# A fused cross-attention and feed-forward layer on one core: a new order around the second norm, and a last batch split by halves of the heads

### Which function is being tuned?

```python
def layer(x, ctx, mask, g_xattn, g_ffn, Wq, bq, Wo, bo, W, s_in, s_k, bias):
    q = heads(layernorm(x) @ Wq.T + bq)            # 16 heads of 16
    k = v = heads(ctx @ Wq.T + bq)
    scores = where(mask == 0, -1e9, q @ k.T / 4)
    att = merge(softmax(scores) @ v)
    x = x + tanh(g_xattn) * (att @ Wo.T + bo)
    u = layernorm(x).astype(bf16)
    y = (fp8(u / s_in) @ fp8(W / s_k)) * (s_in * s_k)
    return x + tanh(g_ffn) * (y.astype(bf16) + bias)
```

### What does the change do?

In the loop: on TensorE, `u_transpose(t)` goes ahead of `scores_by_query(f, 0)`, `weigh_values(c, 1)` ahead of `scores_by_query(f, 2)`, and `scores_by_query(f, 3)` ahead of `ffn(t, 1)`. On ScalarE the copies of a half go together, the first two ahead of `u_quantise(t)`, the other two ahead of `y_scale(t, 0)`. On VectorE `q_float(f, 1)` goes ahead of `first_stats(h)`, `reciprocals(c)` ahead of `residual(r, 0)`, and `residual(r, 1)` with its statistics ahead of the two `output(t)`. On GpSimd `second_deviation(t)` goes ahead of `add_output_bias(i)`. The denominators of the two heads of a pair lie in alternate rows, so that two stores take them out instead of four.

Behind the loop: the values and denominators of each half of the heads get PSUM banks of their own, and the denominator's copy (now on VectorE), transpose, reciprocal and spread are done for one half at a time. The output projection and feed-forward of batch 6 write two banks each instead of `rear_ps` alone. The queues of all engines have a new order.

```diff
-        den = sb("den", [P, S])
+        den = [sb(f"den{m}", [P, S]) for m in range(HALVES)]
-        rden = sb("rden", [P, TILES * H])
+        rden = [sb(f"rden{m}", [P, TILES * H // 2]) for m in range(HALVES)]
-        last_den = front_ps[:, :]
-        last_rden, last_wo = ((score[s][:, 0:S], score[s][:, S:2 * S]) for s in range(2))
+        last_pv = pv_ps[:, :], score[0][:, 0:S]
+        last_den = den_ps[:, :], score[0][:, S:2 * S]
+        last_dent = front_ps[:, :], score[1][:, 0:S]
+        last_rden = den_ps[:, :], score[1][:, S:2 * S]
+        last_wo = score[0][:, 0:S], score[0][:, S:2 * S]
-        last_ut, last_ffn = (pv_ps[:, :].bitcast(BF16), rear_b), (den_ps[:, :], front_ps[:, :])
+        last_ut = score_b[:, 0:2 * S], score_b[:, 2 * S:4 * S]
+        last_ffn = score[0][:, 0:S], score[0][:, S:2 * S]
+        wo_dst = [(rear_ps[:, :], rear_ps[:, :])] * (B - 2) + [(front_ps[:, :], pv_ps[:, :])]
+        ut_dst = [rear_b] * (B - 2) + [front_b]
+        ffn_dst = [(rear_ps[:, :], rear_ps[:, :])] * (B - 2) + [(pv_ps[:, :], den_ps[:, :])]
...
                     values_with_ones(f)
                 else:
                     last_block_values()
+                weighed_copy(c, 0, 0)
+                weighed_copy(c, 0, 1)
                 if has(t):
                     u_quantise(t)
-                weighed_copy(c, 0, 0)
-                weighed_copy(c, 0, 1)
                 if has(g):
                     zt_copy(g, 0)
+                weighed_copy(c, 1, 0)
+                weighed_copy(c, 1, 1)
                 if has(t):
                     y_scale(t, 0)
-                weighed_copy(c, 1, 0)
                 if has(g):
                     zt_copy(g, 1)
                 if has(t):
                     y_scale(t, 1)
-                weighed_copy(c, 1, 1)
...
+                q_float(f, 1)
                 if has(h):
                     first_stats(h)
-                q_float(f, 1)
...
                 split_max(f)
+                reciprocals(c)
                 if has(r):
                     residual(r, 0)
                     second_stats(r, 0)
-                reciprocals(c)
                 if has(t):
                     add_bias(t, 0)
                     add_bias(t, 1)
                 if has(g):
                     q_float(g, 0)
+                if has(r):
+                    residual(r, 1)
+                    second_stats(r, 1)
                 if has(t):
                     output(t, 0)
                     output(t, 1)
-                if has(r):
-                    residual(r, 1)
-                    second_stats(r, 1)
...
                 v_transpose(f)
-                scores_by_query(f, 0)
                 if has(t):
                     u_transpose(t)
+                scores_by_query(f, 0)
                 if has(g):
                     z_transpose(g, 0)
                 scores_by_query(f, 1)
+                weigh_values(c, 1)
                 scores_by_query(f, 2)
                 if has(t):
                     ffn(t, 0)
-                weigh_values(c, 1)
                 if has(g):
                     z_transpose(g, 1)
+                scores_by_query(f, 3)
                 if has(t):
                     ffn(t, 1)
-                scores_by_query(f, 3)
...
             scores_by_key(B - 1, 0)
+            scores_by_key(B - 1, 1)
+            last_weigh_values(0)
+            last_weigh_values(1)
+            last_weigh_values(2)
             u_transpose(t)
-            last_weigh_values(0)
-            scores_by_key(B - 1, 1)
-            last_weigh_values(1)
+            last_weigh_values(3)
+            last_den_transpose(0)
             ffn(t, 0)
+            last_den_transpose(1)
+            last_rden_transpose(0)
             ffn(t, 1)
-            last_weigh_values(2)
-            last_weigh_values(3)
             out_project(r, 0)
-            last_den_transpose()
+            last_rden_transpose(1)
             out_project(r, 1)
-            last_rden_transpose(0)
-            last_rden_transpose(1)
             last_out_project(0)
             last_out_project(1)
             u_transpose(r)
             ffn(r, 0)
             ffn(r, 1)
             last_u_transpose(0)
+            last_ffn_project(0)
             last_u_transpose(1)
-            last_ffn_project(0)
             last_ffn_project(1)
```

More of the change, by code:

```diff
@@ L49, in constants @@
     own_head = ((row[:, None] // DK) % 4 == np.arange(4)[None, :]).astype(np.float32)
[L50 to L53, removed]
+    den = np.zeros((P, 2, DK), np.float32)
+    for hh in range(2):
+        den[hh * KEYS:(hh + 1) * KEYS, hh, :] = 1.0
     own_in_pair = ((row[:, None] // DK) % 2 == np.arange(2)[None, :]).astype(np.float32)
     own_key_half = (row[:, None] // KEYS == np.arange(2)[None, :]).astype(np.float32)
-    f32 = np.concatenate([ident, own_head, own_key_half, den.reshape(P, 64), own_in_pair], 1)
+    f32 = np.concatenate([ident, own_head, own_key_half, den.reshape(P, 32), own_in_pair], 1)
     key_ident = np.tile(np.eye(KEYS, dtype=np.float32), (2, 2))
@@ L88, in sem @@
             return ctx.enter_context(nc.semaphore(name))
-        widths = (P, HPR, 2, 64, 2)
+        widths = (P, HPR, 2, 32, 2)
         cf = sb("cf", [P, sum(widths)])
@@ L94, in build @@
             cf[:, sum(widths[:n]):sum(widths[:n + 1])] for n in range(len(widths)))
-        den_w = den_w.rearrange("p (m c) -> p m c", m=2)
         cb = sb("cb", [P, 4 * P], BF16)
@@ L171, in build @@
         rear_b = rear_ps[:, :].bitcast(BF16)
-        last_den = front_ps[:, :]
-        last_rden, last_wo = ((score[s][:, 0:S], score[s][:, S:2 * S]) for s in range(2))
-        last_att = qf[0]
-        last_ut, last_ffn = (pv_ps[:, :].bitcast(BF16), rear_b), (den_ps[:, :], front_ps[:, :])
+        last_pv = pv_ps[:, :], score[0][:, 0:S]
[3 more added lines that the diff above has]
+        last_wo = score[0][:, 0:S], score[0][:, S:2 * S]
+        last_att = qf[0]
+        front_b, score_b = front_ps[:, :].bitcast(BF16), score[1][:, :].bitcast(BF16)
+        last_ut = score_b[:, 0:2 * S], score_b[:, 2 * S:4 * S]
[3 more added lines that the diff above has]
+        ffn_dst = [(rear_ps[:, :], rear_ps[:, :])] * (B - 2) + [(pv_ps[:, :], den_ps[:, :])]
         last_u = z[:].bitcast(BF16)[:, :, 0:D]
@@ L312, in move_denominators @@
                 for q, side in enumerate((pv[c % 2], weighed)):
-                    sp.dma_start(den_rows[32 * (2 * m + q):32 * (2 * m + q + 1)],
+                    sp.dma_start(den_rows[64 * m + q:64 * (m + 1):2],
                                  side[DK - DK * q:P:32, m].rearrange("j (c t) -> j c t", c=8)).then_inc(den_moved[m], 16)
@@ L324, in store_reciprocals @@
                 wait(sp, rden_loaded, 32 * c)
[L325 to L328, removed]
+                for q in range(2):
+                    sp.dma_start(rden_dram[q:H:2].rearrange("j (c t) -> j c t", c=8), rden_rows[q:P:2]).then_inc(rden_stored, 16)
             def spread_reciprocals(c):
-                sp.wait_ge(rden_stored, 64 * (c + 1))
+                sp.wait_ge(rden_stored, 32 * (c + 1))
                 wait(sp, att_ready, 2 * c)
@@ L437, in _ @@
                 f, g, h, r, t = i + 1, i + 2, i + 3, i - 1, i - 2
-                add_output_bias(i)
                 if has(t):
                     second_deviation(t)
+                add_output_bias(i)
                 if has(h):
@@ L492, in last_spread_reciprocals @@
             def last_spread_reciprocals(m):
-                act.wait_ge(last_rden_ready, 1)
+                act.wait_ge(last_rden_ready, m + 1)
                 nc.scalar.activation(rden_x[:, :, m].rearrange("p t (h e) -> p t h e", e=DK),
-                                     rden[:].rearrange("p (t m h) -> p t m h", t=TILES, m=2)[:, :, m].unsqueeze(
+                                     rden[m][:].rearrange("p (t h) -> p t h", t=TILES).unsqueeze(
                                          3).broadcast_to((P, TILES, 8, DK)), ACT.Copy).then_inc(rdenx_ready, 1)
@@ L514, in weighed_copy @@
                     nc.scalar.activation(weighed[:, m], den_ps[:, :], ACT.Copy).then_inc(weighed_ready, 1)
-            def last_den_copy():
-                act.wait_ge(last_pv_done, 4)
-                nc.scalar.activation(den[:], den_ps[:, :], ACT.Copy).then_inc(last_den_copied, 1)
             def last_pv_copy(m):
@@ L522, in last_pv_copy @@
                 wait(act, att_ready, 2 * (B - 2))
-                nc.scalar.activation(pv[(B - 1) % 2][:, m], pv_ps[:, :], ACT.Copy).then_inc(last_pv_copied, 1)
+                nc.scalar.activation(pv[(B - 1) % 2][:, m], last_pv[m], ACT.Copy).then_inc(last_pv_copied, 1)
             def u_quantise(t):
@@ L528, in u_quantise @@
                 wait(act, y_done, 2 * t)
-                nc.scalar.activation(u8[:], rear_b.rearrange("p (m s) -> p m s", m=HALVES), ACT.Copy,
+                nc.scalar.activation(u8[:], ut_dst[t].rearrange("p (m s) -> p m s", m=HALVES), ACT.Copy,
```

(83 more changed lines are left out.)

### What does the profiler show before the change?

One profiled execution on the slowest core, in us unless ns is written; L12 is line 12 of the kernel. 1 busy time (PEld: TensorE's weight loads), 2 busy tenths in 40 slices (PEclk: granted clock), 3 DMA queues, 4 the chain that ended last, 5 costly groups with the idle time before them and its releaser, 6 DMA issues. The chain is left out here.

```text
span 225.4 us, 3529 instructions
## 1 busy us (share of the span) xinstructions
PE 170.8 (76%) x1156; PEld 85.5 (38%) x1156; DVE 128.5 (57%) x275; ACT 130.2 (58%) x225; POOL 90.0 (40%) x110
## 2 busy tenths in 40 slices
PE   0586555986978999997997999799968546784851
PEld 0242411342345345524642563365245211253630
DVE  2043789466278727965693697269456700147564
ACT  2332704676775599479937974973695335332352
POOL 0628133470537369067508633490344114004110
PEclk9999975899999999999999999999999958799785
DMA  6989700001241140135016211601340151002005
GB/s 202 264 219 356 177 0 0 4 3 28 59 116 26 28 145 4 34 100 158 13 39 163 85 29 29 186 6 29 91 124 14 34 149 51 0 0 94 0 0 186
DMA packets 17649, 18.28 MB, mean 81 GB/s; under 512 B 4192, under 2 KB 13664, under 8 KB 17632
## 3 DMA queue, kind: packets, MB, share of 16 engines
q1 hardware_dynamic: 17632, 18.07, 28.5%
HBM read 11.57 MB, written 4.42 MB: 71 GB/s over the span
## 5 line engine op out<-in xcount | busy, mean ns | idle before, releaser
L718 DVE TENSOR_REDUCE negmax<-score 128x16 f32<-128x1024 f32 x32 | 38.4, 1222 | 40.8 <-PE score L948 40.8
L485 ACT ACTIVATE probs<-score 128x1024 f32<-128x1024 f32 x32 | 31.0, 1015 | 21.1 <-PE score L974 21.1
L375 POOL TENSOR_SCALAR vare<-mv 128x4 f32<-128x4 f32 x15 | 3.8, 255 | 85.2 <-DVE mv L815 57.7
L917 PE MATMUL front_ps<-zT,wq 128*128 128x512 f32 x64 | 33.1, 641 | 1.6 <-DVE qf L713 0.9
L1028 PE MATMUL rear_ps<-wo,att 128*128 128x256 f32 x112 | 27.2, 386 | 4.8 <-POOL att L395 1.8
L395 POOL TENSOR_TENSOR att<-rden_wide,pv 128x512 f32<-128x512 f32 x14 | 17.5, 1273 | 20.6 <-DMA rden_wide<-rden_scratch 20.6
L1028 PEld LDWEIGHTS rear_ps<-wo,att 128*128 128x128 f32 x112 | 20.5, 190 | 12.4 <-issue 8.2
L460 ACT ACTIVATE z<-x_all,minus_mean,rstd 128x256 f32<-128x256 f32 x32 | 16.5, 594 | 12.2 <-POOL minus_mean L381 12.2
L468 ACT ACTIVATE u<-x_all,minus_mean,rstd 128x256 bf16<-128x256 f32 x28 | 14.5, 588 | 9.9 <-POOL minus_mean L381 9.8
L480 ACT ACTIVATE q_hi<-qf 128x512 fp32r<-128x512 f32 x16 | 10.0, 624 | 17.3 <-DVE qf L713 17.3
L971 PE MATMUL score<-qf,k_pairs 32*128 32x512 f32 x128 | 19.4, 676 | 0.0
(11 more groups left out here) (103 smaller groups left out, 289.4 us busy)
## 6 DMA issues: line engine op xcount, KB each, us to landing
rden_wide<-rden_scratch SPq DMA_DIRECT2D x14, 256.0 KB
out_dram<-x_all SPq DMA_DIRECT2D x7, 512.0 KB, 5.9
x_all<-in_x_dram SPq DMA_DIRECT2D x1, 2560.0 KB, 15.4
mask_ti<-in_mask_t_dram SPq DMA_DIRECT2D x16, 128.0 KB, 5.3
pv<-weighed SPq DMA_DIRECT2D x56, 32.0 KB, 2.0
x_all<-in_x_dram SPq DMA_DIRECT2D x3, 512.0 KB, 7.0
ctxT<-in_ctx_t_dram SPq DMA_DIRECT2D x1, 512.0 KB, 6.3
out_dram<-x_all SPq DMA_DIRECT2D x2, 256.0 KB, 2.1
```

Of the source, the lines that this page charges most:

```text
L485: nc.scalar.activation(probs[:, 2 * g:2 * g + 2], score[g % 2][:, :].rearrange("p (a s) -> p a s", a=2), ACT.Exp, scale=float(DK) ** -0.5) ...
L718: nc.vector.tensor_reduce(negmax[:, n], score[n % 2][:, :].rearrange("p (h j) -> p h j", h=H), AX_X, ALU.max, negate=True).then_inc(max_do ...
L917: ins = mm(front_ps[:, :], wq[:, k, m * P:(m + 1) * P], zT[:, k], start=(k == 0), stop=(k == HALVES - 1))
```

### What were the times without the change?

| | before |
|---|---|
| median of 3 runs | 226.33 us |
| the profiled execution's own time | 227.24 us |
| its span in the profile | 225.4 us |
| TensorE busy | 170.8 us (76%) |
| ScalarE busy | 130.2 us (58%) |
| VectorE busy | 128.5 us (57%) |
| GpSimd busy | 90.0 us (40%) |
| granted TensorE clock, mean | 0.931 |
| TensorE busy, 156.85 to 177.70 us | 17.64 us of 20.85 |
| TensorE busy, 177.70 to 190.00 us | 6.57 us of 12.3 |
| TensorE busy, 190.00 to 207.20 us | 10.26 us of 17.2 |
| TensorE busy, 207.20 to 225.40 us | 9.88 us of 18.2 |

### What did the forecast say?

It took a ring through TensorE, VectorE and ScalarE to bound the loop, and batch 6's attention product the last batch: 226.3 - 1 - 12.6 + 2 = 215, rounded up to 215.5 us, range 209.5 to 221.5.

### Did it help?

Run time went down by 4.0%.

The changed kernel took 217.43 us (216.14 to 219.61), beside 226.72 us for the kernel before (the median of four executions now). The ratio is 0.9595, with a 95% interval of 0.9494 to 0.9697: about 4% faster. The prediction was 215.5 us, 209.5 to 221.5. Some executions of either kernel run at a lower granted clock and take longer (219.61 and 231.05 us here), and the ratios leave these out.

A forecast was written before the change was run, and what follows sets the result against it.

The forecast's parts named there:

- The place of the second scores: Last batch: second scores ahead of the transposes of u let the third exp begin near 183, 6 us earlier.
- The last output projection: Last batch: batch 6's attention product, ending at 189.5, sets the pace; projection near 194.6 instead of 207.21, -12.6 us.
- The loop: Loop over batches: net about -0.2 us a turn in five turns, -1 us.
- The loss: Loop: y_scale(t, 1) stands behind one more copy and the output projection waits for it, 0.5 to 0.65 us lost.
- The gain: Loop, second norm: second residual no longer behind the outputs on VectorE, some 0.8 us taken back.
- The 2 us given back: Behind the last output projection: feed-forward of batch 6 and outputs of batch 5 crowd into the 18.2 us, +2 us.
- The sum: Whole kernel: 226.3 - 1 - 12.6 + 2 = 215 us, rounded up for a lower clock where TensorE waits.

The follow-up runs named there:

- the halves joined: Changed kernel, but copies of the first half's values and denominators wait until both halves' values are done; 217.28 us, ratio 0.9589 to the kernel before.

### Why was the prediction right, and where it was not?

**The main cause.** The gain comes from the stretch behind the loop alone. With the new last batch behind the old loop the kernel kept the whole gain (ratio 0.9503, 0.9433 to 0.9574, where the full change had 0.9595); with the new loop in front of the old last batch it kept none (1.0014, 0.9962 to 1.0066). In that stretch the time from the first exp of the last batch to its output projection fell from 29.2 to 15.3 us. Moving the second scores ahead of the transposes of u, and nothing else, cut it to 25.1 us (ratio 0.9845). Putting the last batch first in the queues of all engines, with the old banks, cut it to 20.2 us (0.9716). So most of the 13.9 us, 9.0 us, is the order of the queues. The new banks, the separate chains and the rest of the new order account for the remaining step to 15.3 us, of which about 0.9 us is the early start of the first half and some 1.4 us is a granted clock that was lower in the runs compared with. The rest, about 2.6 us, lies between the kernel with the order alone and the changed kernel with the first half held back; by the rows it is the waits for the one shared bank (0.87 and 0.94 us) and for both halves' reciprocals (0.91 us), but no run isolated it, and none had the new banks in the old order.

**The place of the second scores.** The prediction said that the third exp would begin near 183 instead of 188.74, 6 us earlier. It began at 182.95. What this is worth alone was not said; moving it alone brought the last projection only 4.1 us forward, since the fourth exp then waited for a copy, and the second half's values for the feed-forward of batch 5.

**The last output projection.** The prediction moved it from 207.21 to 194.6, by 12.6 us; it stood at 193.47, 13.7 us earlier. The size was nearly right, the step that led to it was wrong. It said that the attention product of batch 6, ending at 189.5, sets the pace, followed by two projections of 2 us and a transpose of 1 us. In the changed kernel this product ended at 185.74, since its reciprocals were made at 171.72 instead of 175.01 and left through two stores instead of four (the broadcast from HBM was issued at 176.94, before at 180.72), and nothing became faster by it. With the old loop the product did end at 189.6, and the last projection came 16.7 us after the first exp instead of 15.3, a difference that lies wholly in the products with the values at a lower clock, ahead of any use of it. What sets the pace is TensorE's own work: it was busy for 12.65 of the 15.34 us, and 2.11 of the rest is the wait for the first two exps, ahead of the second scores. The first projection of batch 6 then began at 189.57, so that both paths lead to nearly the same time, which was chance. The 1.1 us by which the forecast was short lie behind it: the two projections and the transpose took 3.9 us and not 5.

**The loop.** The prediction gave it -0.2 us a turn and -1 us in all: 0.8 us back by taking the outputs from in front of the second residual, 0.5 to 0.65 us lost by y_scale behind one more copy. From the first exp of batch 2 to that of batch 7, five turns, it took 103.61 us instead of 101.81: +0.36 us a turn. The loss was as forecast: the output projection waited 0.87 us for y_scale instead of 0.31 to 0.36, and from the third exp of a batch to the first of the next the five turns took 0.27 to 0.84 us more, 0.51 on average (four of them 15.74 us, before 15.21 to 15.47). The gain hardly came, and that is the step that failed: from the first exp of a batch to its third the turns took 0.15 us less on average, not 0.8. With the outputs moved behind the statistics, they ran on VectorE at the same time as GpSimd's inverse deviation, whose first two operations grew from 0.23 and 1.04 to 0.63 and 1.39 us: 0.75 us back out of the 0.79 by which the second residual came earlier in the turn of batch 5, counted from its first exp. ScalarE waited nearly as long as before (0.90 us, against 0.93 to 1.18 in four turns). With the outputs taken out from beside these operations, two turns got 0.75 us shorter; in two others the same outputs met a large GpSimd operation, held up the statistics of a later batch behind them, and the turns got 0.49 and 0.63 us longer. Two things ahead of these turns hide the loss. The turn from batch 1 to 2 fell from 19.72 to 18.67 us, as TensorE waited 0.68 instead of 1.83 us for the attention product. And this execution reached the first exp of batch 1 0.6 us earlier (55.85 against 56.45), which is not the change's doing as far as the runs show: with the same new loop it came at 54.92 and at 56.77 in two other kernels. From the first exp of batch 1 to that of batch 7 the new loop took 122.28 us, the old one 121.53: +0.75 us where -1 was forecast. Over the whole front, with the luck of the start, the sum is +0.15 us.

The Trainium skill, "SBUF — State Buffer", section "SBUF: two separate sides", has VectorE and GpSimd arbitrate for one pair of ports with an exclusive lock, which a VectorE operation with two SBUF inputs takes against a GpSimd operation that reads SBUF. The traces agree in both directions: the output (inputs yb and x_all, both in SBUF) lengthens GpSimd's operation on 4 elements a partition from 0.23 to 0.63 us, and GpSimd's addition of 2.37 us lengthens the two outputs from 1.38 to 3.00 us.

**The 2 us given back.** The prediction added 2 us for the stretch behind the last projection; it was 2.74 us. The end hangs on batch 6 as much as on the last batch: the second projection of batch 6 used to end 4.4 us ahead of the last output projection's start, and now it ends with it (193.63 against 193.47). From that end to the last operation of VectorE the kernel took 18.18 us, before 20.03 us. So the work behind batch 6's projection does not take longer; the last batch has caught up with batch 6, and the normalisation and feed-forward of batch 6 stand in front of its own. The last batch's normalised first half was ready at 201.53, but its transposes began at 204.15, behind the feed-forward of batch 6; before, they followed within 0.1 us. And the second half's transposes, which now stand behind the first half's feed-forward product, came 2.24 us after the first ones, before 1.39 us. The granted clock in the stretch was 0.66, before 0.71, and four matmuls of the feed-forward took 1.01 us, at the lower level of 1.2 GHz, instead of 0.60. How the 2.74 us divide between the order and the clock no run separates.

**The sum.** The forecast was 226.3 - 1 - 12.6 + 2, which is 214.7 and was rounded up to 215.5. By the spans it was +0.15 - 13.89 + 2.74, or -11.0 where the sum had -11.6: the tail's gain was set a little low and the loop's too high, and the two nearly cancelled, which is luck. By the medians the change brought 9.3 us. The execution behind the spans is the changed kernel's fastest; where the clock of the middle stretch was 0.90 and not 1.00, that stretch took 1.3 to 1.4 us longer.

### What carries over to other kernels?

Behind a software pipeline the last batch has nothing to hide behind, so its chain belongs first in every queue. One call in front of it that waits for an older batch held the last projection back by 4 us here, and moving only that call exposed the next ones. When two engines share a path to memory, work moved off a critical engine can pay the time back on the neighbour: look at what runs beside an operation in its new place, by the duration of the neighbour's rows, and not only at what it waited for. With the right order and one shared bank each product waited for the reader of the one before (0.87 and 0.94 us), and with separate banks it did not; what separate banks would bring in the old order no run shows.

### What was not expected of the hardware?

GpSimd operations on 4 elements a partition took 0.63 and 1.39 us instead of 0.23 and 1.04 us whenever a VectorE output with two inputs in SBUF ran beside them, in all such turns, to within 0.01 us. This holds in the kernel before too, where only one place had it. The timeline of the kernel before, behind the loop:

```profile
204.57 1.38 DVE L762 SCALAR_TENSOR_TENSOR x_all<-yb,tgate,x_all 128x512 f32<-128x512 bf16 x2
204.74 0.63 POOL L375 TENSOR_SCALAR vare<-mv 128x4 f32<-128x4 f32 x1 [15.24 <-DVE mv L815]
205.46 1.39 POOL L377 TENSOR_TENSOR rstd<-vare,minus_half 128x4 f32<-128x4 f32 x1
```

These rows stood in the trace before the prediction, and could have told it.

The granted clock behind the loop differed between executions of kernels that do the same work there. After the same wait of 2.11 us of TensorE at 180 us, it stayed at 1.00 in one execution and averaged 0.90 over the stretch in two others (the changed kernel with the old loop, and with the halves joined), which is worth 1.3 to 1.4 us. Three executions of the changed kernel had mean clocks of 0.951, 0.943 and 0.936 and took 216.14, 216.74 and 218.12 us. What decides it the runs do not show.
